# Loading five chunks of node features in two transfers each, in a graph-attention layer on eight cores

## The chip, the cores and the metric

The kernel runs on the eight cores of one Trainium2 chip. The cores don't exchange data: each computes 1,024 of the 8,192 output rows from its own copy of the inputs. The metric is the device time of the slowest core, in microseconds (us).

## The reference

One layer of graph attention over 8,192 nodes with 256 features. `x` is normalised by row (layer norm) and clipped at zero; a hyperbolic log map, a product with `W_gcn` and one with `W_att` give `h`; each node attends to its neighbours with weights from `h @ a_att`:

```python
h = jnp.maximum(_layernorm(x, axis=-1), 0.0)
...
e = h @ a_att[:F_] + (h @ a_att[F_:]).T
att = jnp.where(adj > 0, e, MASK_FILL)
att = jax.nn.softmax(att, axis=1)
h_prime = att @ h
...
return x + out
```

The first term of `e` is the same for all neighbours of a row, so the softmax drops it; what is left is one weight per node, and `att @ h` becomes a masked, weighted sum over all 8,192 nodes.

## The kernel before

**Tiles and chunks.** The 8,192 nodes are 64 tiles of 128 nodes (one node per partition). Eight tiles are a chunk (`CHUNKS`, c from 0 to 7): a chunk of `x` is 1 MiB of float32, and lies in memory so that each partition's eight tiles are one run of 8,192 bytes. The core's columns of the adjacency matrix come in 16 groups of four tiles (`GROUPS`, q from 0 to 15), int32 in memory, turned into bf16 on the way by the transfer itself; each row of one tile is 4,096 bytes in memory and 2,048 bytes where it lands.

**Two streams of transfers.** GpSimd (POOL) issues the adjacency groups into a ring of 40 tiles. SyncE (SP) issues the chunks of `x`. The first chunk comes in two halves of four tiles already, with a semaphore each (`x_loaded[0]` and `x_rest_loaded`, lines 359 and 360). Chunks 1 and 2 follow at once. For chunks 3 to 7 SP waits until an adjacency group has landed, by the table `X_AFTER = {3: 1, 4: 3, 5: 5, 6: 7, 7: 9}` (chunk 7 follows group 9), and then issues the whole chunk as one transfer (line 349).

**VectorE (DVE)** runs through the chunks in order. For a chunk c it does a long chain of small operations (`chain`), and fills the gaps with work of other chunks in a fixed order (`fillers`): the masks (line 901) and the low halves (`low`, line 1052) of chunk c-1, the products (line 892) of chunk c+1, and then the row statistics (`bn`, line 865) of chunk c+2, with one short sum over them at the end (line 870). `bn` waits for the semaphore of its chunk at its first tile. The statistics of chunk 7 thus come at the end of the fillers of chunk 5, and the masks and lows of chunk 5 come right behind them, in the chain of chunk 6.

**ScalarE (ACT)** takes a chunk up (`relu`, line 476) when the sum at line 870 is there. **POOL** computes the variance of a chunk once the statistics of all its eight tiles are done, and issues two more adjacency groups behind that for chunks 4 to 6.

**TensorE (PE)** multiplies, for each tile, two halves (high and low) of the weighted features with the mask: 12 matmuls per tile (lines 758 to 760), in the order of the tiles, into sums that stay in PSUM for all 64 tiles. Tile t starts when its mask and its low are there. Tile 40 is the first of chunk 5. After tile 63 comes a tail of some 33 us: the sums are scaled, multiplied with the joined weights, and go through the last nonlinear functions, and the rows are stored.

Of the kernel before, what the change touches and what calls it, by code (L numbers as in the profile page):

```python
# [30 lines left out]
N, D = 8192, 256  # L31
# [8 lines left out]
CHUNKS = tuple((a, a + 8) for a in range(0, TILES, 8))  # L40
HALF = 4
# [4 lines left out]
X_AFTER = {3: 1, 4: 3, 5: 5, 6: 7, 7: 9}  # L46
# [48 lines left out]
def chunk_of(t):  # L95
    return next(c for c, (a, b) in enumerate(CHUNKS) if t < b)


def gnn_kernel(nc, x_nodes, x_rows, adj_a, w_gcn, weights, out):
    with ExitStack() as ctx:  # L100
# [3 lines left out]
        def sem(name):  # L104
            return ctx.enter_context(nc.semaphore(name))
# [74 lines left out]
        x_rest_loaded = sem("x_rest_loaded")  # L180
        half_sums_ready = sem("half_sums_ready")
        x_loaded = [sem(f"x_loaded{c}") for c in range(len(CHUNKS))]
        adj_loaded = [sem(f"adj_loaded{q}") for q in range(GROUPS)]
        xt_loaded = sem("xt_loaded")
        ident_cleared = sem("ident_cleared")
# [107 lines left out]
        def x_chunk(c):  # L293
            a, b = CHUNKS[c]
            return x_nodes[a * P * D:b * P * D].rearrange("(p f) -> p f", p=P)
# [10 lines left out]
        def h_tile(t):  # L306
            return xs[:, t % XRING, :]

        def h_chunk(c):
            a, b = CHUNKS[c]  # L310
            return xs[:, a % XRING:(b - 1) % XRING + 1, :]
# [21 lines left out]
        def slots_of(i):  # L333
            a, b = BATCHES[i]
            return slice(a % RT, (b - 1) % RT + 1)
# [3 lines left out]
        def lows_done(eng, tiles):  # L339
            after(eng, low_ready, tiles)  # L340
# [3 lines left out]
        @block.sync  # L344
        def _(sp):
            def load_x(c):

                lows_done(sp, CHUNKS[c][1] - XRING)
                sp.dma_start(h_chunk(c).rearrange("p t d -> p (t d)"), x_chunk(c)).then_inc(x_loaded[c], 16)

            for c in range(len(CHUNKS)):

                if c in X_AFTER:
                    sp.wait_ge(adj_loaded[X_AFTER[c]], 16)
                if c:
                    load_x(c)
                else:
                    width = HALF * D
                    sp.dma_start(h_chunk(0)[:, 0:HALF, :].rearrange("p t d -> p (t d)"), x_chunk(0)[:, 0:width]).then_inc(x_loaded[0], 16)
                    sp.dma_start(h_chunk(0)[:, HALF:, :].rearrange("p t d -> p (t d)"), x_chunk(0)[:, width:]).then_inc(x_rest_loaded, 16)  # L360
                    sp.dma_start(att_all, weights[:, 0:DH * D + D]).then_inc(att_loaded, 16)
                    sp.dma_start(wgt_all, weights[:, DH * D + D:]).then_inc(weights_loaded, 16)
            sp.wait_ge(adj_loaded[GROUPS - 1], 16)
            lows_done(sp, 5 * RT)
            sp.dma_start(xt, xrow_v).then_inc(xt_loaded, 16)
            sp.wait_ge(flag_ready, 1)
            is_wide = sp.value_load(wide_flag[0:1, 0:1])

            def store(i):
                sp.wait_ge(rows_ready, BATCHES[i][1])  # L370
                sp.dma_start(out_v[:, slots_of(i), :], xt[:, slots_of(i), :]).then_inc(stored, 16)

            for a, b in STORES[:-1]:
                sp.wait_ge(rows_ready, b)
                sp.dma_start(out_v[:, a:b, :], xt[:, a:b, :]).then_inc(stored, 16)
            with sp.If(is_wide != 0):
                sp.wait_ge(stored, 16 * len(STORES))
                sp.sem_inc(fast_done, 1)
                for c, (a, b) in enumerate(CHUNKS):
                    sp.dma_start(h32[:, a:b, :].rearrange("p t d -> p (t d)"), x_chunk(c)).then_inc(x_again, 16)  # L380
                sp.wait_ge(w_cleared, 1)
                sp.dma_start(w_again[1:P, 0, 0:D - 1], w_gcn[0:P - 1, :]).then_inc(w_loaded, 16)
                sp.dma_start(w_again[:, 1, 0:D - 1], w_gcn[P - 1:D - 1, :]).then_inc(w_loaded, 16)
                sp.dma_start(xt, xrow_v).then_inc(xt_again, 16)
                for i in range(len(FAST), len(BATCHES)):
                    store(i)
                sp.wait_ge(stored, 16 * (len(STORES) + RT // BRT))
            sp.wait_ge(stored, 16 * len(STORES))
# [461 lines left out]
        def _(dve):  # L850
# [9 lines left out]
            def bn(t):  # L860
                if t in [a for a, _ in CHUNKS]:
                    dve.wait_ge(x_loaded[chunk_of(t)], 16)
                if t == HALF:
                    dve.wait_ge(x_rest_loaded, 16)
                stats.go(dve.bn_stats(st[:, t, :], h_tile(t)))  # L865

            def mean_sums(c):
# [118 lines left out]
            for t in range(HALF):  # L986
                bn(t)
            half_sums()
            for t in range(HALF, CHUNKS[0][1]):
                bn(t)  # L990
# [14 lines left out]
            for t in range(*CHUNKS[1]):  # L1005
                bn(t)
# [332 lines left out]
def build_program():  # L1339
    nc = bass.Bass("TRN2", target_bir_lowering=False)  # L1340
    f32, i32 = mybir.dt.float32, mybir.dt.int32

    def given(name, shape, dt):
        return nc.dram_tensor(name, shape, dt, kind="ExternalInput").ap()

    args = [
        given("x_nodes", [N * D], f32),
        given("x_rows", [ROWS, D], f32),
        given("adj_a", [N * ROWS], i32),
        given("w_gcn", [D - 1, D - 1], f32),  # L1350
        given("weights", [P, (2 * DH + 1) * D], f32),
        nc.dram_tensor("out_rows", [ROWS, D], f32, kind="ExternalOutput").ap(),
    ]
    gnn_kernel(nc, *args)
    return nc
# [33 lines left out]
```

## Time and profile before

| | |
|---|---|
| median of 3 runs | 186.84 us (186.35 to 187.0) |
| profiled execution, its own time | 187.2 us |
| its span on the slowest core (core 2), first to last instruction | 185.6 us |
| spans of cores 0 to 7 | 183.3, 184.0, 185.6, 182.5, 185.0, 185.3, 183.9, 182.9 us |
| busy time on core 2: PE, DVE, ACT, POOL | 137.6, 136.4, 112.7, 33.1 us |
| granted TensorE clock, mean of core 2 | 0.916 |

Rows of the profile name an engine, a line of the kernel (L865 is line 865) and tiles as written<-read. Times are in us from the start of the core's span; the profile's page and all rows without another core named are of core 2. In rows on transfers, q0 is the queue of POOL (the adjacency), q1 that of SP. A share of 100% there means that the 16 transfer engines of the core were all taken by that queue's packets; sums over 100% occur since packets overlap.

### The profile page before, as it was taken

Reading aid. Unit: us, or ns where it says so; the run is one execution under the profiler, and the core shown is the slowest. Engines: PE = TensorE matmul, PEld = TensorE weight load, DVE = VectorE, ACT = ScalarE, POOL = GpSimd, SP = SyncE. Lnnn points to the kernel's source line nnn. Section 1 sums busy time; section 2 is a strip of 40 time slices with the busy share of each in tenths; the row PEclk is TensorE's granted clock in tenths of the full one; section 3 lists DMA queues with packets and bytes.
Section 4 is the critical chain, followed back from the end, with each engine's and each line's share of the span. In section 5 each row is a group of like instructions: output and inputs, shape, how many; then the busy total and the mean of one; then the engine's idle time right before and its main releaser. Section 6 shows DMA issues by size and latency. Waiting matters only on the chain.

```text
span 185.6 us, 4119 instructions; the slowest of 8 cores (182.5 to 185.6 us)
## 1 busy us (share of the span) xinstructions
PE 137.6 (74%) x883; PEld 93.0 (50%) x883; DVE 136.4 (74%) x602; ACT 112.7 (61%) x424; POOL 33.1 (18%) x93
## 2 busy tenths in 40 slices
PE   0019307999599999999969979999999999960000
PEld 0018204565366666766636646666666656840000
DVE  0387999959999996999499699968783105774770
ACT  3099689775889689569549967950700005675910
POOL 1292015004101602241060130200500000000000
PEclk9999965799799999999999999999999999995555
DMA  3999999999999999999999999999916000000024
GB/s 63 275 320 221 177 173 171 228 215 168 193 247 168 163 203 221 174 164 263 185 159 218 234 170 167 162 152 166 166 26 227 0 0 2 2 7 0 0 90 143
DMA packets 12205, 28.23 MB, mean 152 GB/s; under 512 B 528, under 2 KB 2576, under 8 KB 11280
## 3 DMA queue, kind: packets, MB, share of 16 engines
q0 software_dynamic: 8448, 16.78, 59.5%
q1 hardware_dynamic: 3584, 11.01, 18.3%
q14 instruction: 20, 0.16, 0.3%
q8 instruction: 9, 0.15, 0.3%
q10 hardware_dynamic: 144, 0.13, 0.2%
HBM read 43.65 MB, written 1.05 MB: 241 GB/s over the span
## 4 chain that ended last, share of the span: by engine, by line
PE 29%; DMA 28%; another core or an unknown queue 26%; DVE 5%; ACT 4%; issue 3%; POOL 1%; SPq 1%; DVEq 0%; ACTq 0%; POOLq 0%
DMA ring<-adj_a 19%; PE psum L758 11%; DMA xs<-x_nodes 9%; PE psum L760 6%; PE psum L759 6%; PE psum L790 3%; PE psum L795 2%; DVE xs L1231 2%; DVE st L865 1%; POOL ring L403 1%; ACT xs L618 1%; ACT L613 1%; ACT L618 1%; PE psum L775 1%
## 5 line engine op out<-in xcount | busy, mean ns | idle before, releaser
L758 PE MATMUL psum<-ring,g 128*128 128x512 bf16 x256 | 99.5, 389 | 13.9 <-DVE g L1052 13.9
L760 PE MATMUL psum<-ring,g 128*128 128x259 bf16 x256 | 71.6, 280 | 0.0
L759 PE MATMUL psum<-ring,g 128*128 128x256 bf16 x256 | 71.3, 278 | 0.0
L760 PEld LDWEIGHTS psum<-ring,g 128*128 128x128 f16 x256 | 25.5, 100 | 32.0 <-issue 3.0
L476 ACT ACTIVATE xs<-xs,s 128x256 f32<-128x256 f32 x64 | 31.6, 494 | 13.4 <-DVE s L877 6.7
L758 PEld LDWEIGHTS psum<-ring,g 128*128 128x128 f16 x256 | 25.5, 100 | 18.4 <-issue 15.0
L865 DVE BATCH_NORM_STATS2 st<-xs 128x6 f32<-128x256 f32 x64 | 22.8, 412 | 14.7 <-DMA xs<-x_nodes 14.5
L901 DVE TENSOR_SCALAR ring<-ring,s 128x1024 bf16<-128x1024 bf16 x64 | 31.1, 486 | 2.2 <-DMA ring<-adj_a 2.2
L487 ACT ACTIVATE g<-xs,s 128x256 f16<-128x256 f32 x64 | 28.1, 495 | 5.4 <-DVE s L980 5.3
L1052 DVE SCALAR_TENSOR_TENSOR g<-xs,s,g 128x256 f16<-128x256 f32 x64 | 30.2, 472 | 0.4 <-issue 0.3
L759 PEld LDWEIGHTS psum<-ring,g 128*128 128x128 f16 x256 | 25.3, 99 | 3.7
L482 ACT ACTIVATE junk_a<-xs 128x255 bf16<-128x255 f32 x64 | 25.6, 401 | 0.0
L892 DVE SCALAR_TENSOR_TENSOR junk_v<-xs,v 128x255 bf16<-128x255 f32 x64 | 24.5, 418 | 0.3 <-issue 0.2
L432 POOL CAST ring<-s 128x8 bf16<-128x8 f32 x8 | 2.1, 257 | 65.1 <-DVE s L982 65.1
L403 POOL DMA_DIRECT2D ring<-adj_a x16 | 12.4, 779 | 6.7 <-DMA xs<-x_nodes 6.5
L582 ACT ACTIVATE xs<-psum,sc 128x512 f32<-128x512 f32 (+1 forms) x4 | 2.0, 584 | 18.7 <-PE psum L760 18.7
L476 ACT ACTIVATION_READ_ACCUMULATOR xs<-xs,s 128x1 f32 x64 | 12.0, 187 | 0.0
L482 ACT ACTIVATION_READ_ACCUMULATOR junk_a<-xs 128x1 f32 x64 | 12.0, 187 | 0.0
L716 PE MATMUL psum<-ring 128*128 128x256 f32 x4 | 2.0, 664 | 13.2 <-DVE ring L1000 13.2
L790 PE MATMUL psum<-wj,xs 128*128 128x257 f32 x32 | 8.3, 382 | 0.2 <-issue 0.2
L506 ACT ACTIVATE s<-s 128x8 f32<-128x8 f32 x8 | 1.7, 209 | 10.5 <-DVE s L941 10.5
L716 PEld LDWEIGHTS psum<-ring 128*128 128x128 f32 x4 | 1.2, 322 | 13.3 <-issue 13.1
(148 smaller groups left out, 141.9 us busy)
## 6 DMA issues: line engine op xcount, KB each, us to landing
ring<-adj_a POOLq DMA_DIRECT2D x16, 1024.0 KB, 43.8
xs<-x_nodes SPq DMA_DIRECT2D x7, 1024.0 KB, 11.1
xs<-x_nodes SPq DMA_DIRECT2D x2, 512.0 KB, 7.0
xs<-x_rows SPq DMA_DIRECT2D x1, 1024.0 KB, 6.0
out_rows<-xs SPq DMA_DIRECT2D x3, 256.0 KB, 2.8
ring<-weights SPq DMA_DIRECT2D x1, 384.0 KB, 7.8
ring<-weights SPq DMA_DIRECT2D x1, 256.0 KB, 8.6
out_rows<-xs SPq DMA_DIRECT2D x1, 128.0 KB, 2.3
```

Source lines behind the costliest of these rows:

```text
L403: pool.dma_start(ring[:, slots, 0:ROWS], adj_group(q)).then_inc(adj_loaded[q], 16)
L476: act.activation(h_tile(t), h_tile(t), ACT.Relu, bias=nsum[:, t:t + 1], scale=2.0, accum_out=hs[:, t:t + 1]).then_inc(h_ready, 1)
L482: act.activation(junk_a[:, t % 2, 1:D], h_tile(t)[:, 1:D], ACT.Square, accum_out=ny2[:, t:t + 1]).then_inc(h_squared, 1)
L487: act.activation(g[:, t, 0, :], h_tile(t), ACT.Copy, scale=gr[:, t:t + 1]).then_inc(high_ready, 1)
L758: pe.matmul(acc_a[h][0], lhs, mask[:, ROWS_B:ROWS_B + BANK], **flags)
L759: pe.matmul(acc_b[h], lhs, mask[:, 0:ROWS_B], **flags)
L760: i = pe.matmul(acc_a[h][1], lhs, mask[:, ROWS_B + BANK:ROWS + MEANS], **flags)
L790: pe.matmul(zp[k % ZBUFS], agg[:, h, rows], wj[:, h, :], start=(h == 0), stop=False)
L865: stats.go(dve.bn_stats(st[:, t, :], h_tile(t)))
L892: dve.scalar_tensor_tensor(out=junk_v[:, t % 2, 1:D], in0=h_tile(t)[:, 1:D], scalar=1.0, in1=v[:, 1:D], op0=ALU.mult, op1=ALU.mult, accum_ ...
L901: dve.tensor_scalar(edges, edges, 0.0, beta[:, t:t + 1], ALU.is_gt, ALU.mult).then_inc(mask_ready, 1)
L1052: dve.scalar_tensor_tensor(out=g[:, t, 1, :], in0=h_tile(t), scalar=gr[:, t:t + 1], in1=g[:, t, 0, :], op0=ALU.mult, op1=ALU.subtract).the ...
```

## The change

The chunks 3 to 7 come in two transfers: the first four tiles and the last four, each 128 partitions by 4,096 bytes, issued one right behind the other by SP. The second has a semaphore of its own. `bn` waits for the first at the chunk's first tile and for the second at its fifth. Line 870 and all that follows stay as they were, for the whole chunk.

```diff
+        x_halves_loaded = {c: sem(f"x_half_loaded{c}") for c in X_AFTER}
...
                 lows_done(sp, CHUNKS[c][1] - XRING)
-                sp.dma_start(h_chunk(c).rearrange("p t d -> p (t d)"), x_chunk(c)).then_inc(x_loaded[c], 16)
+                if c in X_AFTER:
+                    width = HALF * D
+                    sp.dma_start(h_chunk(c)[:, 0:HALF, :].rearrange("p t d -> p (t d)"), x_chunk(c)[:, 0:width]).then_inc(x_loaded[c], 16)
+                    sp.dma_start(h_chunk(c)[:, HALF:, :].rearrange("p t d -> p (t d)"), x_chunk(c)[:, width:]).then_inc(x_halves_loaded[c], 16)
+                else:
+                    sp.dma_start(h_chunk(c).rearrange("p t d -> p (t d)"), x_chunk(c)).then_inc(x_loaded[c], 16)
...
                 if t == HALF:
                     dve.wait_ge(x_rest_loaded, 16)
+                if chunk_of(t) in X_AFTER and t == CHUNKS[chunk_of(t)][0] + HALF:
+                    dve.wait_ge(x_halves_loaded[chunk_of(t)], 16)
                 stats.go(dve.bn_stats(st[:, t, :], h_tile(t)))
```

## Rows read from the trace of the kernel before

**Rows 1.** The page: busy by engine, and the transfer engines in 40 slices.
```profile
PE 137.6 (74%) x883; PEld 93.0 (50%) x883; DVE 136.4 (74%) x602; ACT 112.7 (61%) x424; POOL 33.1 (18%) x93
...
DMA  3999999999999999999999999999916000000024
```
**Rows 2.** Waits: us in total, times, longest.
```profile
DVE st L865 <- DMA xs<-x_nodes: 14.5, 6, 6.1
PE psum L758 <- DVE g L1052: 13.9, 4, 8.7
```
**Rows 3.** The chain that ended last: start, us, what.
```profile
46.21 0.33 SPq L349
...
96.43 9.94 DMA xs<-x_nodes
...
106.47 2.72 DVE st L865 x8
...
109.79 0.49 DVE g L1052
```
**Rows 4.** Timeline of PE: start, us, what, [idle before <-releaser].
```profile
48.36 0.51 PE L758 MATMUL psum<-ring,g 128*128 128x512 bf16 x1 [2.22 <-DVE g L1052]
...
94.94 0.38 PE L758 MATMUL psum<-ring,g 128*128 128x512 bf16 x1 [1.60 <-DVE g L1052]
...
110.42 0.38 PE L758 MATMUL psum<-ring,g 128*128 128x512 bf16 x1 [1.38 <-DVE g L1052]
```
**Rows 5.** Timeline of DVE, same columns: the statistics of chunks 3 to 7.
```profile
41.10 0.75 DVE L865 BATCH_NORM_STATS2 st<-xs 128x6 f32<-128x256 f32 x2 [2.07 <-DMA xs<-x_nodes]
...
59.68 1.71 DVE L865 BATCH_NORM_STATS2 st<-xs 128x6 f32<-128x256 f32 x5
...
74.26 2.71 DVE L865 BATCH_NORM_STATS2 st<-xs 128x6 f32<-128x256 f32 x8 [1.58 <-DMA xs<-x_nodes]
...
90.57 1.73 DVE L865 BATCH_NORM_STATS2 st<-xs 128x6 f32<-128x256 f32 x5 [2.41 <-DMA xs<-x_nodes]
...
104.82 0.08 DVE L892 DVE_READ_ACCUMULATOR junk_v<-xs,v 128x1 f32 x1
106.47 2.71 DVE L865 BATCH_NORM_STATS2 st<-xs 128x6 f32<-128x256 f32 x8 [1.57 <-DMA xs<-x_nodes]
```
**Rows 6.** Transfers, 101 to 104 us: packets, MB, share of 16 engines by queue.
```profile
DMA packets 166, 0.83 MB, mean 276 GB/s; under 512 B 4, under 2 KB 4, under 8 KB 85
...
q1 hardware_dynamic: 81, 0.66, 61.1%
q0 software_dynamic: 85, 0.17, 46.1%
```
**Rows 7.** Transfers, 106.5 to 116.5 us, the adjacency alone.
```profile
q0 software_dynamic: 836, 1.65, 106.6%
```
**Rows 8.** Transfers by SP: size of one, median us from issue to landing (page; 45 to 47 us).
```profile
xs<-x_nodes SPq DMA_DIRECT2D x2, 512.0 KB, 7.0
...
xs<-x_nodes SPq DMA_DIRECT2D x1, 1024.0 KB, 10.8
```
**Rows 9.** Transfers, 105 to 105.5 us: SP's queue.
```profile
q1 hardware_dynamic: 14, 0.06, 29.9%
```
**Rows 10.** Transfers, 4 to 6 us: SP's queue with the halves of chunk 0.
```profile
q1 hardware_dynamic: 80, 0.32, 103.7%
```
**Rows 11.** Timelines of PE on core 4 and core 5, as in rows 4.
```profile
93.14 0.38 PE L758 MATMUL psum<-ring,g 128*128 128x512 bf16 x1 [2.36 <-DVE g L1052]
...
108.64 0.38 PE L758 MATMUL psum<-ring,g 128*128 128x512 bf16 x1 [0.97 <-DVE g L1052]
```
**Rows 12.** Stretches of core 4: busy time by engine, granted clock, DMA share, GB/s.
```profile
92.00:94.00 2.00, 0.86 (x4) 0.47 (x5) 2.00 (x9) 1.58 (x6) 1.50 (x6) 0.88 1.08 175
94.00:96.00 2.00, 2.00 (x9) 1.10 (x8) 2.00 (x9) 0.88 (x5) 1.71 (x3) 0.50 1.14 165
96.00:98.00 2.00, 2.00 (x12) 1.25 (x11) 1.98 (x8) 1.98 (x9) 0.00 (x0) 0.77 1.04 169
```

## The prediction

> **What bounds the kernel now.** I read the page first: PE and DVE are both busy for 74% of the span, so neither average says what limits; the row of the transfer engines says more, nines from the second slice to the 29th [rows 1]. For three quarters of the span the 16 transfer engines have no free time. Then the waits: DVE lost 14.5 us in six waits for `x`, and PE lost 13.9 us in four waits for DVE's lows [rows 2]. The chain that ended last ties these together: chunk 7 is issued at 96.43 us behind an adjacency group, takes 9.94 us to land, its eight statistics run from 106.47 us, the mask and low of tile 40 follow, and PE takes tile 40 up [rows 3]. The timeline of PE shows that this is its last wait for DVE: it stands 2.22 us before 48.36, 1.60 us before 94.94 and 1.38 us before 110.42 us, where tile 40 starts, and never again for a low [rows 4]. So what decides the end on this core is the moment when the statistics of chunk 7 are done. Earlier gains on PE disappear in the wait at 110.42; a delay or gain of the statistics of chunk 7 goes through to the end one for one, a gain by 1.38 us at most.
>
> **What the change takes away.** The statistics of a chunk start when all of it is there; eight take 2.71 us [rows 5], so four take 1.36 us. If the first half lands early enough, these 1.36 us lie ahead of the second half's landing. DVE is free for them: its last product before the statistics of chunk 7 ends at 104.82 + 0.08 = 104.90 us, and then it waits 1.57 us [rows 5]. On chunk 4 there is nothing to take: issued at 46.21 us [rows 3] and 10.8 us under way [rows 8] it is there at 57.0 us, and DVE comes at 59.68 without a wait [rows 5]. Chunks 3, 5 and 6 have waits of 2.07, 1.58 and 2.41 us [rows 5], and the same gain or loss as chunk 7, but it ends in the wait at 110.42.
>
> **What it adds.** Small things first. SP issues one more transfer per chunk, 0.33 us for one [rows 3]; the second is issued while the first still has several us to go, and nothing stands behind it in SP's queue but the next chunk's wait, so it costs nothing. DVE gets one more wait per chunk; behind it stand the other four statistics, line 870, and the masks and lows of the chunk before last, and ACT's `relu` and POOL's variance (with the two adjacency issues behind it) wait for these. All of them move by what the chunk's last statistic moves, no more. One more completion packet per engine and chunk costs between nothing and one turn of the adjacency, 0.19 us (below); I take nothing.
>
> The large thing is the share of the transfer engines. While a chunk of `x` comes in, it goes against the adjacency, packet by packet: from 101 to 104 us SP's queue moved 81 packets and POOL's 85, and as only 85 of all are under 8 KB, those of `x` are rows of 8,192 bytes [rows 6]. (The stretches 51 to 54, 68 to 71 and 84 to 87 us of the other chunks have the same nearly equal counts.) So the queues take turns, a row each. One turn reads 8,192 bytes of `x` and 4,096 of adjacency. In bytes read, 81 x 8,192 + 85 x 4,096 in 3 us is 337 GB/s; the adjacency alone, 836 packets of 4,096 bytes in 10 us, is 342 GB/s [rows 7]. The two are equal: the engines are paced by bytes read, and the size of the row costs nothing in itself.
>
> A chunk is 128 rows on 16 engines, eight per engine. Before, eight rows of `x` meet eight packets of adjacency. After, a chunk is 16 rows of 4,096 bytes per engine, which meet 16 packets of adjacency: eight more are let through before the chunk's end. One packet of the adjacency takes 10 us x 16 / 836 = 0.191 us of an engine [rows 7], so the second half lands 8 x 0.191 = 1.53 us later than the whole chunk did. The transfer itself grows from 8 x (12,288 bytes at 342 / 16 GB/s = 0.575 us) = 4.60 us to 16 x 0.383 = 6.13 us, and the first half is through after 3.07 us, 1.53 us before the old end. So it lands at about 104.85 us, when DVE comes free, and its four statistics are hidden fully.
>
> The bounds: the second half is late by nothing if `x` keeps its share of two thirds. Upward, rows of 4,096 bytes at the start of the kernel, the halves of chunk 0, took 2 us x 16 x 1.037 / 80 = 0.415 us each [rows 10]; at that price 16 of them take 16 x (0.415 - 0.191) = 3.6 us more on top. I take 1.53 us: that stretch is the first traffic of the kernel with nothing beside it, and the rows at the chunks themselves show no price per row.
>
> The adjacency groups that gate the issue of the chunks don't move: the queue always has some, bytes read are the same, and each chunk is through long before the next gate.
>
> **The sum.** Second half late, +1.53; four statistics hidden, -1.36; small things, 0: the statistics of chunk 7 end +0.17 us later, and so does the span. 187.2 + 0.17 = 187.37 us for an execution like the profiled one. The median of the runs shown, 186.84, lies 0.36 below it, so I predict 187.0 us. What is meant to be hidden is hidden, and the price for it is the same size.
>
> A rule that speaks against the change is in the Trainium skill's page Perfetto Trace Analysis, section DMA Optimizations: splitting a transfer can let a part start sooner if the transfer engines are generally idle. Here they are not [rows 1]; by that rule there is no gain, as in the sum.
>
> **The rivals.**
>
> 1. *The share of `x` doesn't depend on its row (faster).* If an engine takes several short rows of `x` in one turn, the second half lands when the whole chunk did, and all of the 1.36 us are a gain on chunk 7 of core 2. Core 5 waits 0.97 us there [rows 11], and a little more between the modelled end of its last matmul and its next, so it gains some 1.1, from 185.3 to 184.2; core 2 goes from 185.6 to 184.2, core 4 gains at chunk 6. The time is 187.2 - 1.36 = 185.84, or 185.5 on the scale of the median. Against it: equal counts of packets with rows of two sizes [rows 6]. For it: the rows show turns for rows of 8,192 bytes only. The Trainium skill's page DMA: Bandwidth & Descriptors, section Queues, rings and completion order, says that an engine drains a packet of about 9 to 17 descriptors from one ring before it switches; by that, a half chunk's rows on an engine would pass in one turn, and this rival would hold. The trace does not agree at 8,192 bytes: 81 against 85.
>
> 2. *The second transfer waits for the first to land (slower).* Chunk 7's last rows pass soon after 105 us, 14 packets up to 105.5 with the completions among them [rows 9], and the chunk has landed at 96.43 + 9.94 = 106.37 us [rows 3]: some 1.2 us from the last data to the landing. If the second half's rows start only then, it is late by 1.2 more: +1.37 in all, 188.2 on the median's scale. It decides from about 0.4 us of such a gap on. Against it: the halves of chunk 0 land 7.0 us after their issue at the median [rows 8] although issued one behind the other, so there is no such gap where nothing else runs.
>
> 3. *PE's clock falls in the longer wait (slower).* On core 4 PE waited 2.36 us for chunk 6 [rows 11], and its granted clock then fell to 0.50, the 1.2 GHz level [rows 12]. The price is the lost share of three stretches: 2 x (0.12 + 0.50 + 0.23) = 1.70 us. On core 2 a wait of 1.60 us was followed by matmuls at full rate, one of 2.22 us by longer ones, 0.51 for 0.38 [rows 4]. The wait for tile 40 becomes 1.38 + 0.17 = 1.55 us, inside what passed. It decides if chunk 7 is later than I think by over half a us: 188.7. A fall at chunk 6 costs little, as the wait at 110.42 takes it up.
>
> **How the numbers follow.** My forecast, 0.62; rival 1, 0.19; rival 2, 0.09; rival 3, 0.10. About 0.3% (0.56 us) is what a measurement of this kernel can tell from no change. Of the forecast's 0.62, 0.53 lie within it, 0.07 above (a price per row, the completions) and 0.02 below. Faster 0.19 + 0.02 = 0.21; same 0.53; slower 0.07 + 0.09 + 0.10 = 0.26. The likeliest case alone spans 186.5 to 187.7. The range holds rivals 1 and 2 with the spread of the runs shown, and leaves out rival 3 and the upper bound of the row's price: 185.3 to 188.3.
>
> **What would show it.** In the changed kernel, while chunk 7 comes in, SP's and POOL's queues should still move equal counts of packets, now with none of 8 KB, and SP's rows should need about 6 us instead of 4.6. DVE should wait twice: little for the first half of chunk 7, and some 1.6 us between its fourth and fifth statistic. From the issue of chunk 7 to its last statistic's end should take 12.9 us against 109.18 - 96.43 = 12.75. PE's wait before tile 40 should be near 1.5 us. If x's bytes per us stay as they were, rival 1 holds; if there is a stretch without rows of `x` between the halves, rival 2; if matmuls after tile 40 are long, rival 3. What would make the forecast wrong most easily is the arbitration at rows of 4,096 bytes, which no row here shows beside the adjacency.

## The result, and the profile after

The changed kernel takes 193.55 us at the median (192.11 to 195.09), the kernel before, on the same chips, 187.06. The ratio is 1.0305, 95% interval 1.0263 to 1.0347: 3.0% slower, where I forecast 187.0 us with 185.3 to 188.3. The profiled execution of the changed kernel took 195.09 us, 1.5 above the median, and the ratio leaves it out as a slow one; it serves here for where the time goes, the ratio for how much. Its lines have moved: the issues of `x` are L352 and L353, the statistics L873, the low L1060, the first matmul of a turn L764.

The chain that ended last, on the slowest core (core 3), from the issue of chunk 7 on; it answers to [rows 3]:

```profile
98.87 0.33 SPq L352
...
99.24 13.15 DMA xs<-x_nodes
...
112.49 1.42 DVE st L873 x4
...
114.51 0.49 DVE g L1060
```

Against the slowest core before: the issue at 98.87 instead of 96.43 us is +2.44. From the issue of the first half to the landing of the second, 99.24 + 13.15 - 98.87 = 13.52 us instead of 9.94, is +3.58. From the landing to the last statistic, 113.90 - 112.39 = 1.51 us instead of 2.81, is -1.30. Together the low of tile 40 starts 4.72 us later, 114.51 against 109.79.

The timelines of DVE and, below, of PE on this core, start, duration, idle time before and its releaser, answer to [rows 4, 5]:

```profile
109.27 1.41 DVE L873 BATCH_NORM_STATS2 st<-xs 128x6 f32<-128x256 f32 x4 [1.84 <-DMA xs<-x_nodes]
112.49 1.41 DVE L873 BATCH_NORM_STATS2 st<-xs 128x6 f32<-128x256 f32 x4 [1.81 <-DMA xs<-x_nodes]
```

```profile
97.56 0.38 PE L764 MATMUL psum<-ring,g 128*128 128x512 bf16 x1 [1.23 <-DVE g L1060]
...
115.13 0.59 PE L764 MATMUL psum<-ring,g 128*128 128x512 bf16 x1 [3.47 <-DVE g L1060]
```

DVE now waits twice, and the four statistics between the two waits are hidden. But the first half is taken up at 109.27, some 10.4 us after its issue: not sooner than the whole chunk landed before. PE waits 3.47 us before tile 40 instead of 1.38, and its first matmul there is long. Stretches of PE show why (columns as in [rows 12]):

```profile
115.00:117.00 2.00, 1.87 (x7) 1.03 (x8) 2.00 (x11) 0.85 (x4) 0.83 (x4) 0.50 1.11 157
117.00:119.00 2.00, 2.00 (x9) 0.95 (x7) 2.00 (x7) 1.89 (x10) 0.00 (x0) 0.50 1.04 156
119.00:121.00 2.00, 2.00 (x10) 1.14 (x9) 1.98 (x9) 1.65 (x8) 0.00 (x0) 0.59 1.08 163
```

The granted clock is 0.50, the 1.2 GHz level, until some 120 us: 2 x (0.50 + 0.50 + 0.41) = 2.8 us lost. With the 4.72 us this makes the 7.5 us between the spans of the two slowest cores, 193.1 and 185.6. On this core, and on core 5 (0.54 and 0.61 in the same stretches), the clock adds to the lateness; core 7 had 1.00 after a wait of 3.09 us before tile 40. On cores 1, 2, 4 and 6 PE waits for the last time before tile 32, the first of chunk 4, whose lows come behind the statistics of chunk 6: 3.20 to 4.06 us, and then too the clock falls to 0.50. There it is chunk 6 that comes too late.

Now the transfers. First the rows of the first half of chunk 7, 104 to 106.5 us, then those of the second, 108.5 to 110.5 us, same core; they answer to [rows 6]:

```profile
DMA packets 128, 0.39 MB, mean 156 GB/s; under 512 B 0, under 2 KB 0, under 8 KB 128
...
q0 software_dynamic: 65, 0.13, 46.8%
q1 hardware_dynamic: 63, 0.26, 46.0%
```

```profile
q0 software_dynamic: 96, 0.20, 54.6%
q1 hardware_dynamic: 95, 0.37, 51.4%
```

The counts are equal, 63 to 65 and 95 to 96: a row each in turn, as forecast. But a turn takes 2.5 us x 16 / 63 = 0.63 us in the first half and 2 x 16 / 95 = 0.34 us in the second. In the first half 128 packets of 4,096 bytes in 2.5 us are 210 GB/s read, against 337 GB/s in [rows 6]. A turn with a row of 4,096 bytes there takes as long as one with 8,192 did before (3 us x 16 / 81 = 0.59 us), and the adjacency beside it loses that time too.

The loss adds up over the chunks, but not on all cores. SP's issues of chunk 7 are at 98.38, 94.72, 93.73, 98.87, 94.75, 98.72, 94.87 and 98.08 us on cores 0 to 7; before, they were within 93.50 and 96.43. Four of the cores, one of each neighbouring pair, have fallen back by some 4 us, the others not at all. Between 29 and 93 us core 3's transfers land 191 GB/s, against 197 before on the same core.

### The profile page after: what moved, and what is told of

The parts are those of the page before. It is cut to its first block, busy times and chain, and to the rows that moved or that the text cites. A ratio compares the mean times of both kernels' runs of the same rounds, so it can differ in the third digit from the quotient of the medians.

```text
span 193.1 us, 4129 instructions; the slowest of 8 cores (185.3 to 193.1 us)
## 1 busy us (share of the span) xinstructions
PE 138.9 (72%) x883; PEld 93.2 (48%) x883; DVE 137.1 (71%) x602; ACT 112.7 (58%) x424; POOL 33.7 (17%) x93
## 4 chain that ended last, share of the span: by engine, by line
DMA 29%; PE 29%; another core or an unknown queue 25%; DVE 4%; ACT 4%; issue 3%; SPq 2%; POOL 1%; DVEq 0%; ACTq 0%; POOLq 0%
DMA ring<-adj_a 19%; PE psum L764 12%; DMA xs<-x_nodes 10%; PE psum L766 6%; PE psum L765 6%; PE psum L796 3%; PE psum L801 2%; DVE xs L1239 1%; POOL ring L409 1%; ACT xs L624 1%; SPq L353 1%; DVE st L873 1%; SPq L352 1%; ACT L619 1%
## 5 line engine op out<-in xcount | busy, mean ns | idle before, releaser
L764 PE MATMUL psum<-ring,g 128*128 128x512 bf16 x256 | 100.3, 392 | 19.8 <-DVE g L1060 19.8
L764 PEld LDWEIGHTS psum<-ring,g 128*128 128x128 f16 x256 | 25.7, 100 | 24.8 <-issue 21.2
L873 DVE BATCH_NORM_STATS2 st<-xs 128x6 f32<-128x256 f32 x64 | 23.1, 412 | 18.6 <-DMA xs<-x_nodes 18.4
L1060 DVE SCALAR_TENSOR_TENSOR g<-xs,s,g 128x256 f16<-128x256 f32 x64 | 30.3, 474 | 0.3 <-issue 0.2
L512 ACT ACTIVATE s<-s 128x8 f32<-128x8 f32 x8 | 1.7, 209 | 10.4 <-DVE s L949 10.4
## 6 DMA issues: line engine op xcount, KB each, us to landing
xs<-x_nodes SPq DMA_DIRECT2D x12, 512.0 KB, 10.4
xs<-x_nodes SPq DMA_DIRECT2D x2, 1024.0 KB, 13.1
```

Source lines behind the costliest of these rows:

```text
L764: pe.matmul(acc_a[h][0], lhs, mask[:, ROWS_B:ROWS_B + BANK], **flags)
L1060: dve.scalar_tensor_tensor(out=g[:, t, 1, :], in0=h_tile(t), scalar=gr[:, t:t + 1], in1=g[:, t, 0, :], op0=ALU.mult, op1=ALU.subtract).the ...
```

## The experiments

Ratios are to the kernel before on the same chip in the same rounds.

| run | ratio, 95% interval | median us |
|---|---|---|
| the change | 1.0305 (1.0263 to 1.0347) | 193.55 |
| halves as contiguous blocks | 1.0112 (1.0080 to 1.0144) | 189.50 |
| one transfer of short rows | 1.0121 (1.0056 to 1.0186) | 189.26 |
| halves by partitions | 1.0205 (1.0177 to 1.0232) | 191.20 |
| change for chunk 7 alone | 1.0067 (1.0034 to 1.0099) | 188.76 |
| change for chunks 3 to 6 | 1.0245 (1.0175 to 1.0316) | 192.13 |
| second half issued first | 1.0436 (1.0372 to 1.0500) | 195.12 |
| statistics wait for both | 1.0349 (1.0281 to 1.0418) | 193.48 |
| rows 8,192 bytes apart, with gaps | 1.0627 (1.0546 to 1.0708) | 199.31 |
| rows 12,288 bytes apart, with gaps | 1.0094 (1.0062 to 1.0127) | 188.48 |
| kernel before, chunk 7 behind group 8 | 0.9984 (0.9963 to 1.0005) | 186.36 |
| change, chunk 7 behind group 8 | 1.0270 (1.0223 to 1.0317) | 192.24 |
| contiguous, chunk 7 behind group 8 | 1.0008 (0.9981 to 1.0034) | 187.19 |

**Is it the rows' place in memory, or the start of a transfer?** Only the host's layout of chunks 3 to 7 and the source of the two transfers differ from the change; what they write is the same:

```diff
-                    sp.dma_start(h_chunk(c)[:, 0:HALF, :]..., x_chunk(c)[:, 0:width])...
+                    sp.dma_start(h_chunk(c)[:, 0:HALF, :]..., x_half(c, 0))...
```

> The changed kernel, but each half chunk lies in memory as a block of its own, so that the rows of 4,096 bytes of a transfer follow one another without gaps. Theory A (a row that reads only the front of an 8,192-byte stretch holds an engine as long as the whole stretch would): no row skips anything, both halves take the same time, a turn of one x row and one adjacency row takes about 0.38 us, a chunk about 6.1 us, and the time is near 187 to 188 us. Theory B (the first eight rows per engine of any transfer of SP are slow, whatever they read): the first half still takes some 4.7 us and the second 2.9, and the time stays near 193 us.

Nearly two thirds of the loss go, 3.05% to 1.12%. On core 7, 100 to 102 us (first half) and 103 to 105 us (second):

```profile
q1 hardware_dynamic: 78, 0.32, 59.1%
```

```profile
q1 hardware_dynamic: 93, 0.34, 45.5%
```

Turns of 0.41 and 0.34 us, no slow half. Chunk 7 is issued at 93.68 to 95.48 us on all cores, as before. Theory B falls; the place in memory is what counts. The time is still 1.5 to 2.5 us above what theory A gave. On the slowest core (core 7) PE waits 3.00 us before tile 40, and its clock is 0.50 and 0.75 in the two stretches of 2 us behind it: some 1.5 us are lost there.

**Short rows in one transfer.** The layout of the last run, one transfer of 16 rows per engine:

```diff
+                    src = x_nodes[a * P * D:b * P * D].rearrange("(h p f) -> p h f", h=2, p=P)
+                    sp.dma_start(h_chunk(c).rearrange("p (h t) d -> p h (t d)", h=2), src).then_inc(x_loaded[c], 16)
```

> Whole chunks as in the kernel before, one transfer and one wait each, but the chunk lies in memory as two blocks of four tiles, so that the one transfer consists of rows of 4,096 bytes. Theory A: rows of a block are neighbours, the short row costs only the eight more turns with the adjacency, the chunk takes about 6.1 us instead of 4.6 and lands 1.5 us later, and nothing is hidden: about 188.4 us. Theory B: the first eight rows of an engine are slow, the next eight quick, 7.6 us a chunk, about 193 to 194 us. If a second transfer is what costs: 187 us, as before.

On its slowest core chunk 7 takes, issue to landing (last column):

```profile
xs<-x_nodes SPq DMA_DIRECT2D x1, 1024.0 KB, 12.5
```

On the eight cores it is 11.7 to 12.6 us, mean 12.1, against 9.6 to 10.0, mean 9.85, before. That is the price of sixteen turns for eight with nothing else changed: +2.26 us, where I had 1.53, and the time goes up by as much (0.0121 x 187.05 = 2.26, by its interval 1.0 to 3.5). With the contiguous halves of the last run the second half of chunk 7 lands 11.5 to 13.0 us after the issue of the first, mean 12.1 as well, so the second transfer as such costs nothing that shows. The two runs take the same time although only the first hides four statistics. In the two profiled executions this is the work of one core, whose clock fell: the median span of the contiguous halves is 185.4 us, that of the short rows 186.2, but the slowest cores have 188.0 and 186.9.

**Two transfers with rows of 8,192 bytes.** Split by partitions, `[0:P // 2]` and `[P // 2:P]`, both waited for at the first tile.

> Two transfers for each of chunks 3 to 7, but split by partitions (64 and 64), so that every row keeps its 8,192 bytes; the statistics wait for both at the chunk's first tile. Theory A: nothing is changed for the rows, a chunk takes 4.6 us as before, about 187 us. Theory B, or a price of the second transfer by itself: some us more per chunk, 189 us or above.

Slower by 2%, against what theory A gave. From 103 to 105 us on core 5 SP's queue moved 50 packets, a turn of 0.64 us, and chunk 7 was issued between 94.75 and 98.19 us. A transfer over half of the partitions has a price of its own that this study doesn't explain, so the run tells nothing on two transfers as such; the pair of runs above does.

**Chunk 7 alone, and chunks 3 to 6 alone.**

```diff
-                if c in X_AFTER:
+                if c == 7:
```

> The change for chunk 7 alone; chunks 3 to 6 come whole. If the loss adds up over the chunks because the gates of the later chunks move back (the issue of chunk 7 at 98.4 us on half of the cores against 94.5 before), chunk 7 is issued at 94 to 96 us again, only its own slower landing is left, 13.2 us against 9.9 for the second half less 1.36 hidden, and the time is 188 to 189 us. If chunk 7's own landing is all of it, the time stays near 193 us.

> The change for chunks 3 to 6, chunk 7 whole: the complement of the run with chunk 7 alone. If the loss adds up from two parts, the later issue of chunk 7 (up to 4 us on half of the cores) and its own landing (1.7 us in that run), this gives the first part alone: 190.5 to 192 us. If the chunks before the last don't matter, 187 us.

0.67% and 2.45% add up to 3.12%, within the intervals the 3.05% of the change. With chunk 7 alone (core 5; issue at 93.62 us), the halves are taken up at

```profile
103.16 1.41 DVE L873 BATCH_NORM_STATS2 st<-xs 128x6 f32<-128x256 f32 x4 [0.88 <-DMA xs<-x_nodes]
106.24 1.41 DVE L873 BATCH_NORM_STATS2 st<-xs 128x6 f32<-128x256 f32 x4 [1.67 <-DMA xs<-x_nodes]
```

9.5 and 12.6 us after the issue: the first half comes when the whole chunk did, the second some 3 us later, less 1.36 hidden. With chunks 3 to 6 alone, chunk 7 comes whole, but behind a gate that is late on half of the cores: issued at 99.53 us on core 1, at 94.84 on core 5. The time is as expected, but not by the path expected: on the slowest core (core 2) the chain that ended last does not go through chunk 7. It goes through chunk 6, whose second half, issued at 81.27 us, takes 14.33 us to land, and PE waits for the last time before tile 32:

```profile
81.27 14.33 DMA xs<-x_nodes
...
98.13 0.49 DVE g L1060
```

```profile
98.75 0.59 PE L764 MATMUL psum<-ring,g 128*128 128x512 bf16 x1 [4.12 <-DVE g L1060]
```

So the 2.45% are, on that core, the lateness of chunk 6 and a clock of 0.50 for the 6 us from 98 us on; the later issue of chunk 7 is not waited for.

**First reading of a stretch, a gap, or the spacing?** Three runs. In the first the two transfers change places (both waited for). In the second each half row gets a slot of 8,192 bytes of its own, the rest of which is never read; in the third the slots are 12,288 bytes. The statistics start as in the change in the last two:

```diff
+            first = CHUNKS[3][0] * P * D + (2 * (c - 3) + h) * P * 2 * HALF * D
+            return x_nodes[first:first + P * 2 * HALF * D].rearrange("(p f) -> p f", p=P)[:, 0:HALF * D]
```

> The changed kernel with the two transfers of a chunk issued in the other order (the last four tiles first); the statistics wait for both at the chunk's first tile, so nothing is hidden. If what is slow is the first reading of a stretch of 8,192 bytes (theory A), the transfer issued first is the slow one again, turns of about 0.59 us and then of 0.36, and the time is that of the changed kernel plus the 1.36 us that are not hidden, about 195 us. If the front of a stretch is what is slow to read, the order of slow and quick turns is reversed.

> The changed kernel, but each half row of 4,096 bytes of chunks 3 to 7 lies in a slot of 8,192 bytes of its own in memory, whose other half is never read. Theory A: every row is now the first and only reader of its stretch, both halves are slow, 16 turns of about 0.59 us or 9.4 us a chunk, the gates move back further, and the time is 196 us or more. If the stride of 8,192 bytes as such were harmless and the second half of the changed kernel quick by itself: turns of 0.36 to 0.40 us in both halves, 189 us.

> As the run with gaps, but the slots of the half rows are 12,288 bytes apart instead of 8,192, so that the rows fall on even and odd stretches of 4,096 bytes in turn. If the spacing of 8,192 bytes is what slows the rows (all rows of a transfer on every second stretch of 4,096 bytes): even turns near 0.40 us in both halves, as with the contiguous blocks, and about 189.5 us. If it is the gap (a row whose neighbours are not read): slow turns as in the run with gaps of 8,192, 196 us or more.

Second half first: 4.4% slower, but on core 0 the transfer of chunk 7 issued first is the quick one, 87 packets in 2 us (0.37 us a turn), and the other the slow one, 50 in 2 us (0.64); for chunk 6 on the same core it is the other way round. Slots of 8,192 bytes, core 1, SP's queue from 109.5 to 111 us and from 114 to 116 us:

```profile
q1 hardware_dynamic: 64, 0.26, 47.9%
```

```profile
q1 hardware_dynamic: 45, 0.18, 48.0%
```

The first half is quick, 0.375 us a turn, although every row is the first and only reader of its stretch; the second half is slow, 0.71. On core 0 it is the first that is slow (46 in 2 us) and the second quick (98). So theory A as I had put it falls too: what is slow is not the first reading. But 12,288 bytes, core 3, 100 to 102 and 103 to 105 us:

```profile
q1 hardware_dynamic: 84, 0.34, 55.7%
```

```profile
q1 hardware_dynamic: 81, 0.32, 54.2%
```

0.38 and 0.40 us, even, and the ratio falls from 1.0627 to 1.0094 with larger gaps. What makes one of the halves slow is the spacing of 8,192 bytes between rows of 4,096. The Trainium skill's page DMA: Bandwidth & Descriptors, section Latency and other measured facts, reports slower copies at large power-of-two distances between the rows of the partitions, 164 GB/s at 2 MiB and 103 at 4 MiB, and the full rate, 214, at 4 MiB with 4 KiB more. The two runs agree in kind, at far smaller distances, 8,192 against 12,288 bytes, where a transfer read as little as 45 rows in 2 us instead of 81 to 84.

**Is the hiding worth its 1.36 us?** `t == CHUNKS[chunk_of(t)][0]` for the second wait.

> The changed kernel's transfers, but the statistics wait for both halves at the chunk's first tile: the hiding is taken away and the transfers are left. By the step of the prediction that four statistics are hidden: 1.36 us more than the changed kernel, about 195 us. If the first half comes too late to hide anything: the same as the changed kernel, 193.5 us.

The ratio rises from 1.0305 to 1.0349, with intervals that overlap: the run can't tell 0.8 us from nothing or from 1.36. That the four statistics are hidden is shown by the timeline alone. The transfers are those of the change, and the profiled execution (193.44 us) shows the same: chunk 7 is issued at 97.81 to 99.03 us on four cores, one of each neighbouring pair, and at 93.60 to 95.90 on the others, and on core 0 a turn takes 0.68 us from 104 to 106 us (47 rows) and 0.33 from 108.5 to 110.5 (98 rows).

**Chunk 7 issued earlier.** `7: 8` for `7: 9` in `X_AFTER`, for the kernel before, the change, and the contiguous halves.

> The kernel before, with chunk 7 issued behind adjacency group 8 instead of group 9, some 8 us earlier; nothing is split. If the landing of chunk 7 sets the end, as the prediction says: DVE's wait for chunk 7 (0.7 to 1.6 us by core) and PE's wait before tile 40 (0.5 to 1.4 us) vanish, and the time falls by 0.5 to 1.4 us, to about 186. If something else sets the end: no change.

> The changed kernel with chunk 7 issued behind group 8. If the lateness of chunk 7 is what the change costs: PE's wait before tile 40 (0.4 to 3.5 us) vanishes and 2 to 4 us of the 6 come back, 189.5 to 191.5 us; what is left is the lateness of chunk 6. If the change costs elsewhere: 193.5 us as without.

> Contiguous half blocks and chunk 7 issued behind group 8. The later landing of chunk 7 is hidden by the earlier issue; what is left is the 0.9 to 2 us by which chunk 6 is late, partly taken up later: 186.5 to 188 us. If the split with contiguous rows has a value of its own, it is faster than the whole chunks with the same gate.

The kernel before gains nothing that is clear of its interval. Chunk 7 is no longer waited for, but DVE waits for the adjacency group that chunk 7 now goes ahead of (core 7):

```profile
97.55 0.48 DVE L901 TENSOR_SCALAR ring<-ring,s 128x1024 bf16<-128x1024 bf16 x1 [1.86 <-DMA ring<-adj_a]
```

The wait has moved from one queue to the other; on six of the eight cores PE still waits 0.78 to 1.52 us before tile 40. The change gets back 0.35% by the ratios, some 0.65 us, with intervals that overlap, and not 2 to 4 us: its lateness sits in chunk 6 already. On its slowest core PE waits 3.65 us before tile 32, at 98.57 us, and its clock falls there. The contiguous halves with this gate are as the kernel before (1.0008); no version here is clearly faster than it.

## Why the prediction was wrong

*The step that failed* is the sentence that the engines are paced by bytes read and that "the size of the row costs nothing in itself". It compared rows of two lengths that both leave no gaps in memory, and carried this to rows that skip every second 4,096 bytes. The one group of rows with this pattern was in my hands: the halves of chunk 0, 0.415 us a row [rows 10]. I set them aside as the first traffic of the kernel. As an upper bound they gave 1.53 + 3.6 us of lateness; measured on the slowest core were 3.58. Over the eight cores the second half of chunk 7 lands 12.0 to 13.8 us after the issue of the first, mean 13.1, or 3.2 later than the whole chunk did: 2.26 of this come with even rows too, some 1.0 with the spacing.

*From that step follows a second*, that the gates "don't move". In the slow halves the adjacency loses as much as `x`, and over four chunks the issue of chunk 7 falls back by 4 us on half of the cores. The runs with part of the chunks give the chunks ahead of chunk 7, their gates and their landings together, 2.45% of the 3.05%.

*A third is the path*, that a loss at chunks 3, 5 and 6 "ends in the wait at 110.42". On cores 1, 2, 4 and 6 of the changed kernel PE waits 3.20 to 4.06 us before tile 32, for chunk 6, and not again before tile 40: no later wait takes that loss up.

*The lateness from the turns* was the right mechanism, mis-sized: 1.53 us by the turns, 2.26 measured with even rows. In the windows shown a turn took 0.34 to 0.41 us, for 0.383, so the turn doesn't account for the difference; where the rest comes from is open. This term alone would have put the forecast out of its range: the contiguous halves, without the spacing, took 189.50 us, above 188.3.

*The wait of 1.55 us before tile 40*, "inside what passed", became 3.47 on the slowest core, and rival 3, the clock, came true on seven of the eight cores of the profiled execution, after the wait before tile 32 or tile 40, as an addition to the lateness.

*What held:* the queues take turns, a row each, at 4,096 bytes too (rival 1 was out); four statistics are hidden; the second transfer doesn't wait for the first to land (rows of `x` pass without a break between the halves); on the slowest core the end follows the low of tile 40. The statement that a gain at chunk 7 would go through to the end was too narrow: with the earlier chunk 7 of the last runs the adjacency came late instead (a wait of 1.86 us on core 7).

*Open:* why one half is slow and the other quick, and which of them it is, by chunk and core; why the loss falls on one core of each pair; and the price of a transfer over half of the partitions. Whether neighbouring cores take the bandwidth from each other was not tried.

## What to carry to other kernels

Before a load is cut, look at what the cut does to the rows in memory: cutting along the row here turned stretches of 8,192 bytes into rows of 4,096 at a spacing of 8,192, which cost more than all that the earlier start could hide, while the same cut with the halves stored as blocks of their own cost little over a third of it. Where two queues share the transfer engines row by row, as here, shorter rows also give away share (12.1 us to land instead of 9.85), and with no idle time on the engines an earlier landing of chunk 7 was a later one of the adjacency. And the row that looks like an odd start of the kernel may be the only one with the pattern that a change is about to use everywhere.

## What the runs showed of the hardware

Rows of 4,096 bytes at a distance of 8,192 took 0.63 to 0.71 us a turn beside the adjacency in the slow half of a chunk and 0.33 to 0.38 in the quick half; at a distance of 4,096 or 12,288 bytes, 0.34 to 0.41 in both. PE's clock fell to 0.50 after a wait of 3.47 us on core 3 of the changed kernel, and not after 3.09 us on core 7; in the kernel before it fell to 0.50 after 2.36 us on core 4 [rows 11, 12], so the length of the wait alone didn't decide it.
